# Where the weight splits stand in the aggregation loop of a two-layer graph kernel: one half in each of fourteen turns, or two in the turns with two edge products

## The chip, the cores and the metric

One core of a Trainium2 chip runs the whole program. The metric is device time in microseconds, the median of several executions. The engines are TensorE (PE; its weight loads are the rows PEld), VectorE (DVE), ScalarE (ACT), GpSimd (POOL) and SyncE (SP, which here only issues transfers).

## What is computed

Two graph layers stand one behind the other over 10000 nodes with 512 features and 5000 edges sorted by destination. Cut to what matters:

```python
# layer 1: H = X @ W, normalised messages, summed by destination
norm = dinv[src] * dinv[dst]
out = segment_sum(H[src] * norm[:, None], dst) + b
x = layernorm(x + leaky(out))
# layer 2: r = [x[src], x[dst], edge_attr] @ Wr.T + br
q = x @ Wq.T;  k = r @ Wk.T;  v = r @ Wv.T
attn = softmax of (q[dst] * k) over the edges of one destination
out = x + (segment_sum(v * attn, dst) @ Wo.T + bo)
x = layernorm(x + batchnorm(out))
```

The sum over a node's edges is taken before the product with W, so the first loop over edges works on the rows of x. The part `edge_attr @ Wr.T` of layer 2 needs nothing from layer 1 and is computed in the same loop.

## The kernel before

The program has four stages, each engine with its own instruction list: the prologue, which ends in the aggregation loop; the node stage (79 tiles of nodes); the edge stage (20 blocks of 256 edges); and the finish. All fp32 products are made from halves: an operand is rounded to a high part (`_hi`), the rest is the low part (`_lo`), and `product` (L207 to L209) adds the three products low*high, high*low and high*high. One product of a 128-row tile with a 512 x 512 weight is 12 such matmuls.

The **aggregation loop** runs over j = 0 to 20 (NB = 20) in the functions `sync_program`, `scalar_program`, `tensor_program` and `vector_program` of `prologue_stage`. Turn j handles two tiles of gathered rows, 2j and 2j+1: ScalarE scales them (`scale_rows`, L453), TensorE turns them (`turn_x`, L606), VectorE sums runs of equal destination with scans along the row (`scan`, four scans of L717 per tile), TensorE turns the sums of the turn before back (`turn_back`, L613), ScalarE scales and copies them (`sum_rows`, L459), and SyncE stores them in `sum_table`. In the profile the scaled tiles are `acc_x` (even) and `acc_xx` (odd), and the copied sums `sum_y` and `sum_xx`.

Beside this the loop fills TensorE with **edge products**: `edge_part(t)` for the tiles in `ahead(j)`. Those 26 tiles lie over 20 turns, so the turns 3, 6, 9, 13, 16 and 19 have two of them ("long turns") and the others one. Each needs `turn_ea` (L589), `high` on ScalarE (L442), `low` on VectorE (L709), the product, and `part_rows` on ScalarE (L447). `high` and `low` run one turn ahead.

The **weight splits** are the third thing in the loop. The 8 weights are 16 halves of 128 x 1024 elements, which SyncE loads into `over_lo` (named `rows_over_w_lo` in the profile). `weights_high(i)` on ScalarE (L437) rounds half i into `w_hi`, and `weights_low(i)` on VectorE (L705) subtracts that from the original into `w_lo`. Halves 0 and 1 are split before the loop. Turn j below LATER = 14 splits half j + 2, on both engines as the last thing of the turn. The node stage uses halves 2 and 3, the edge stage the others.

Every engine runs its list in order. The waits that matter here: `turn_x(t)` waits until `scan(t - 2)` is done (two PSUM banks in turn); `scan(t)` waits for `turn_x(t)`; `low(t)` waits for `high(t)`; `weights_low(i)` waits for `weights_high(i)`; `sum_rows(t)` waits for `turn_back(t)`, and for the store of `sum_rows(t - 2)`; the edge product of t waits for `low(t)`.

Of the kernel before, what the change touches and what calls it, by code (L numbers as in the profile page):

```python
# [40 lines left out]
NB = EP // BE  # L41
# [5 lines left out]
WR_EDGE, W0, WR_SRC, WR_DST, WQ, WK, WV, WO = range(8)  # L47
NW = 8
WH = K * D // 2
LATER = 2 * (NW - 1)  # L50
HOMES = 12


# [209 lines left out]
def prologue_stage(nc, g):  # L263
# [8 lines left out]
    with ExitStack() as ctx:  # L272
# [53 lines left out]
        def first_and_second(j):  # L326
            tiles = list(ahead(j)) if j <= NB else []
            return tiles[0:1], tiles[1:2]


    def sync_program(sp):
        def load_ea(t):
# [98 lines left out]
    def scalar_program(act):  # L431
# [7 lines left out]
        def high(t):  # L439
            act.wait_ge(ea_t, t + 1)  # L440
            wait(act, r_mm, t - R + 1)
            nc.scalar.copy(ea_hi[:, t % R, :, :], by_k(ps_ea[t % 2][:])).then_inc(ea_hi_ok, 1)  # L442
# [54 lines left out]
        for j in range(NB + 1):  # L497
            one, two = first_and_second(j)
            next_one, next_two = first_and_second(j + 1)
            if j == NB:  # L500
                first, second, third, fourth = ahead(j)
                part_rows(first)
                sum_rows(2 * j - 2)
                sum_rows(2 * j - 1)
                high(third)
                part_rows(second)
                high(fourth)
                part_rows(third)
                part_rows(fourth)
                continue  # L510
            scale_rows(2 * j + 2)
            scale_rows(2 * j + 3)
            for t in next_one:
                high(t)
            for t in one:
                part_rows(t)
            if j >= 1:
                sum_rows(2 * j - 2)
            for t in next_two:
                high(t)  # L520
            for t in two:
                part_rows(t)
            if j >= 1:
                sum_rows(2 * j - 1)
            if j < LATER:
                weights_high(j + 2)

    def gpsimd_program(pool):
        def rows_of(table, to, t, i):
# [162 lines left out]
    def vector_program(dve):  # L692
# [133 lines left out]
        for j in range(NB + 1):  # L826
            next_one, next_two = first_and_second(j + 1)
            if j == NB:
                for t in ahead(j)[2:]:
                    low(t)  # L830
                continue
            scan(2 * j)
            for t in next_one:
                low(t)
            scan(2 * j + 1)
            for t in next_two:
                low(t)
            if j < LATER:
                weights_low(j + 2)

    return sync_program, scalar_program, gpsimd_program, tensor_program, vector_program

# [1227 lines left out]
```

## Time and profile before

| | us |
|---|---|
| median of 3 runs | 1402.07 (1397.08 to 1403.12) |
| profiled execution | 1388.16 |
| its span in the trace | 1386.4 |
| PE busy in the span | 1311.5 (95%) |
| DVE busy in the span | 1090.0 (79%) |
| turns 0 to 20 of the loop, in the trace | 49 to 204 |

Times in the trace count from the span's start. "Busy" is the time in which an instruction of the engine ran; the bracket behind a row of the timeline is the idle time of that engine just before, and what ended it. Turn j begins on TensorE with the `acc_x` row of L606: turn 2 at 58.63, turn 3 at 70.96, turn 4 at 81.83, turn 5 at 86.75, turn 6 at 93.68, turn 7 at 101.69, turn 9 at 113.69, turn 12 at 136.87 and turn 17 at 171.59.

### The profile page before, as it was taken

The numbers are of one execution on the slowest core, as the hardware profiler recorded it, in microseconds if no ns is written. First come the engines' busy times: TensorE is split into PE (matmuls) and PEld (weight loads), VectorE is DVE, ScalarE is ACT, GpSimd is POOL, SyncE is SP. The second block draws the span as 40 slices with busy tenths as digits, with TensorE's granted clock in tenths as the row PEclk, the third lists the DMA queues.
The fourth block names the chain that finished last, engine by engine and source line by source line (L and its number), as shares of the span: only waits on it lengthen the run. The fifth ranks groups of instructions, "written<-read, shape, count | busy, mean of one in ns | idle before, by whom it ended". The sixth has DMA issues, their size and how long they took to land. (4 is left out here: it accounts for less than half of the span.)

```text
span 1386.4 us, 21971 instructions
## 1 busy us (share of the span) xinstructions
PE 1311.5 (95%) x6585; PEld 1056.3 (76%) x6585; DVE 1090.0 (79%) x2038; ACT 633.1 (46%) x1186; POOL 828.0 (60%) x762
## 2 busy tenths in 40 slices
PE   7888999999999799999999999999999999859997
PEld 6676878888888688888888888888888888634443
DVE  6476748999999525788888888888888888868887
ACT  3466646777777412223333223333222223247786
POOL 3455616676676534555656666666666665558885
PEclk9999999999999899999999999999999999879999
DMA  8698776778777433434444444444444444759955
GB/s 285 227 296 298 254 249 197 240 240 244 246 243 236 153 98 79 135 103 141 125 135 125 132 128 133 131 129 137 137 137 131 134 130 143 245 205 357 306 195 186
DMA packets 128302, 257.97 MB, mean 186 GB/s; under 512 B 21459, under 2 KB 21907, under 8 KB 128114
## 3 DMA queue, kind: packets, MB, share of 16 engines
q1 hardware_dynamic: 97490, 175.31, 38.0%
q0 software_dynamic: 29920, 80.38, 20.1%
q10 hardware_dynamic: 832, 1.57, 0.3%
q8 instruction: 27, 0.44, 0.1%
q14 instruction: 33, 0.27, 0.1%
HBM read 197.18 MB, written 73.60 MB: 195 GB/s over the span
## 5 line engine op out<-in xcount | busy, mean ns | idle before, releaser
L207 PE MATMUL ps<-w_lo,w_hi 128*128 128x512 f32 (+2 forms) x1140 | 415.0, 364 | 6.2 <-DVE w_lo L1456 3.4
L208 PE MATMUL ps<-w_hi,w_lo 128*128 128x512 f32 (+2 forms) x1140 | 409.6, 359 | 0.0
L209 PE MATMUL ps<-w_hi 128*128 128x512 f32 (+2 forms) x1140 | 409.3, 359 | 0.0
L207 PEld LDWEIGHTS ps<-w_lo,w_hi 128*128 128x128 f32 x1140 | 216.4, 190 | 38.6 <-DVE w_lo L1456 5.0
L209 PEld LDWEIGHTS ps<-w_hi 128*128 128x128 f32 x1140 | 216.3, 190 | 32.1
L208 PEld LDWEIGHTS ps<-w_hi,w_lo 128*128 128x128 f32 x1140 | 216.7, 190 | 29.8
L1240 POOL TENSOR_TENSOR acc_x<-acc_x,node_rows 128x512 f32<-128x512 f32 x72 | 116.0, 1611 | 79.0 <-DMA node_rows<-x_table 74.8
L906 POOL TENSOR_TENSOR node_y<-node_z,node_x 128x512 f32<-128x512 f32 x79 | 102.9, 1302 | 72.0 <-DVE node_agg L999 37.8
L207 PE MATMUL ps<-w_lo,agg_hi 128*128 128x512 f32 x316 | 132.0, 418 | 1.5 <-DVE agg_lo L970 1.5
L209 PE MATMUL ps<-w_hi,agg_hi 128*128 128x512 f32 x316 | 125.1, 396 | 0.0
L208 PE MATMUL ps<-w_hi,agg_lo 128*128 128x512 f32 x316 | 124.5, 394 | 0.0
L1442 DVE TENSOR_TENSOR_SCAN v_turned<-coef_all,carry,v_turned 128x256 f32<-128x256 f32 x76 | 112.4, 1534 | 0.7
L1200 POOL DMA_INDIRECT edge_rows<-x_table,edge_gather_idx x72 | 80.2, 1115 | 42.2 <-POOL edge_gather_idx L1196 28.5
L1894 POOL DMA_INDIRECT rows_over_w_lo<-msg_table,last_edge x79 | 79.8, 1010 | 22.1 <-issue 15.8
L1331 ACT CAST w_hi<-v_turned 128x1024 fp32r<-128x1024 f32 x17 | 17.9, 1051 | 159.4 <-DVE v_turned L1442 159.4
L1466 DVE TENSOR_TENSOR k_rows<-ps,bk_row 128x512 f32<-128x512 f32 x40 | 27.5, 690 | 72.5 <-PE ps L209 66.1
L1929 PE MATMUL ps<-rows_over_w_lo,ident 128*128 128x512 f32 x158 | 82.7, 605 | 1.6 <-POOL rows_over_w_lo L1900 1.5
L531 POOL DMA_INDIRECT node_sum<-in_x,edge_idx x40 | 47.0, 1175 | 60.8 <-ACT acc_x L453 36.8
L910 POOL DMA_INDIRECT node_sum<-sum_table,last_edge x75 | 73.0, 974 | 16.0 <-DVE node_agg L999 3.9
L926 ACT COPY node_z<-ps 128x512 f32<-128x512 f32 x79 | 46.4, 587 | 65.4 <-PE ps L209 51.3
L1354 ACT ACTIVATE v_turned<-ps,bv_col 128x256 f32<-128x256 f32 x76 | 29.9, 476 | 94.8 <-PE ps L209 94.8
L1223 POOL TENSOR_TENSOR k_rows<-k_rows,q_rows 128x512 f32<-128x512 f32 x38 | 49.2, 1297 | 40.0 <-DVE k_rows L1466 39.7
(262 smaller groups left out, 2935.3 us busy)
## 6 DMA issues: line engine op xcount, KB each, us to landing
node_x<-in_x SPq DMA_DIRECT2D x79, 256.0 KB
x_table<-node_x SPq DMA_DIRECT2D x79, 256.0 KB, 2.1
node_rows<-x_table SPq DMA_DIRECT2D x79, 256.0 KB
coef_all<-coef_table SPq DMA_DIRECT2D x38, 512.0 KB
edge_part<-part SPq DMA_DIRECT2D x40, 256.0 KB
out_dram<-rows_over_w_lo SPq DMA_DIRECT2D x40, 256.0 KB
node_x<-in_ea SPq DMA_DIRECT2D x38, 256.0 KB
msg_table<-dst_rows_and_msg SPq DMA_DIRECT2D x38, 256.0 KB
```

What stands on the lines that cost most here:

```text
L207: pe.matmul(to, left[0], right[1], start=first, stop=False, skip_group_check=onto)
L208: pe.matmul(to, left[1], right[0], start=False, stop=False, skip_group_check=onto)
L209: return pe.matmul(to, left[0], right[0], start=False, stop=last, skip_group_check=onto)
L531: return nc.gpsimd.indirect_dma_start(out=to, out_offset=None, in_=table, in_offset=at)
L906: nc.gpsimd.tensor_tensor(y[:, i % RY, :], z[:, i % 2, :], xr[:, i % RX, :], ALU.add).then_inc(y_ok, 1)
L910: nc.gpsimd.indirect_dma_start(out=rn[:, t % RS, :], out_offset=None, in_=g.sum_table, in_offset=bass.IndirectOffsetOnAxis(ap=g.last_edge[ ...
L1200: nc.gpsimd.indirect_dma_start(out=rows[:, q, o, :], out_offset=None, in_=g.x1_table, in_offset=bass.IndirectOffsetOnAxis(ap=at, axis=0)). ...
L1223: nc.gpsimd.tensor_tensor(k_rows[:, q, :], k_rows[:, q, :], q_rows[:, q, :], ALU.mult).then_inc(qk_ok, 1)
L1240: nc.gpsimd.tensor_tensor(g.acc_x[r, :], g.acc_x[r, :], node[r, q, :], ALU.add).then_inc(x_added, 1)
L1442: v.tensor_tensor_scan(vt[:, s, m, :], coef[:, m, 0, :], vt[:, s, m, :], carry[:, m:m + 1], ALU.mult, ALU.add).then_inc(scan_ok, 1)
L1894: nc.gpsimd.indirect_dma_start(out=u(k), out_offset=None, in_=g.msg_table, in_offset=bass.IndirectOffsetOnAxis(ap=g.last_edge[:, k:k + 1], ...
L1929: pe.matmul(bank(j), g.ident[:], u(j), start=False, stop=True).then_inc(sum_ok, 1)
```

## The change

`LATER` goes, and a function `splits(j)` says which halves a turn splits. Turns 0 and 1 still split one half each (2 and 3). The twelve others (4 to 15) go to the six long turns, two in each: 4 and 5 in turn 3, 6 and 7 in turn 6, and so on to 14 and 15 in turn 19. The first half of a turn's list now stands early: on ScalarE behind `high(next_one)` and ahead of `part_rows`, on VectorE between `low(next_one)` and `scan(2j + 1)`. The second stands at the turn's end, as before. The transfers, the numbers of instructions and the buffers stay as they are.

```diff
-LATER = 2 * (NW - 1)
...
+        long_turns = [j for j in range(NB) if len(ahead(j)) == 2]
+
+        def splits(j):
+            if j < 2:
+                return [j + 2]
+            n, later = len(long_turns), 2 * NW - 4
+            if j not in long_turns:
+                return []
+            i = long_turns.index(j)
+            return list(range(4 + i * later // n, 4 + (i + 1) * later // n))
...
@@ scalar_program
             for t in next_one:
                 high(t)
+            for i in splits(j)[:1]:
+                weights_high(i)
             for t in one:
                 part_rows(t)
...
                 sum_rows(2 * j - 1)
-            if j < LATER:
-                weights_high(j + 2)
+            for i in splits(j)[1:]:
+                weights_high(i)
@@ vector_program
             scan(2 * j)
             for t in next_one:
                 low(t)
+            for i in splits(j)[:1]:
+                weights_low(i)
             scan(2 * j + 1)
             for t in next_two:
                 low(t)
-            if j < LATER:
-                weights_low(j + 2)
+            for i in splits(j)[1:]:
+                weights_low(i)
```

ScalarE in turns 0 and 1, before. L437 is `weights_high`, L453 `scale_rows`, L442 `high`, L447 `part_rows`, L459 `sum_rows`:

```order
L442 CAST ea_hi<-ps 128x512
L447 COPY part<-ps 128x512
L437 CAST w_hi<-rows_over_w_lo 128x1024
L453 ACTIVATE acc_x<-node_sum,dinv_src 128x512
L453 ACTIVATE acc_xx<-node_sum,dinv_src 128x512
L442 CAST ea_hi<-ps 128x512
L447 COPY part<-ps 128x512
L459 ACTIVATE sum_y<-ps,dinv_dst 128x512
L459 ACTIVATE sum_xx<-ps,dinv_dst 128x512
L437 CAST w_hi<-rows_over_w_lo 128x1024
```

The same place with the change, where ten lines more of code make L447 `weights_high`, L463 `scale_rows`, L452 `high`, L457 `part_rows` and L469 `sum_rows`:

```order
L452 CAST ea_hi<-ps 128x512
L447 CAST w_hi<-rows_over_w_lo 128x1024
L457 COPY part<-ps 128x512
L463 ACTIVATE acc_x<-node_sum,dinv_src 128x512
L463 ACTIVATE acc_xx<-node_sum,dinv_src 128x512
L452 CAST ea_hi<-ps 128x512
L447 CAST w_hi<-rows_over_w_lo 128x1024
L457 COPY part<-ps 128x512
L469 ACTIVATE sum_y<-ps,dinv_dst 128x512
L469 ACTIVATE sum_xx<-ps,dinv_dst 128x512
```

The rounding has moved ahead of the part copy and, in turn 1, ahead of both sums.

VectorE in turns 3 and 4, before. The rows of L717 are the scans (four to a tile), L709 is `low`, L705 `weights_low`:

```order
L717 SCALAR_TENSOR_TENSOR node_x<-goes_on,node_x,ps 128x128 x4
L709 TENSOR_TENSOR ea_lo<-ps,ea_hi 128x512
L717 SCALAR_TENSOR_TENSOR node_x<-goes_on,node_x,ps 128x128 x4
L705 TENSOR_TENSOR w_lo<-rows_over_w_lo,w_hi 128x1024
L717 SCALAR_TENSOR_TENSOR node_x<-goes_on,node_x,ps 128x128 x4
L709 TENSOR_TENSOR ea_lo<-ps,ea_hi 128x512
L717 SCALAR_TENSOR_TENSOR node_x<-goes_on,node_x,ps 128x128 x4
L705 TENSOR_TENSOR w_lo<-rows_over_w_lo,w_hi 128x1024
```

The same turns with the change (L729 the scans, L721 `low`, L717 `weights_low`), and the first scans of turn 5, which now follow those of turn 4 with nothing between:

```order
L729 SCALAR_TENSOR_TENSOR node_x<-goes_on,node_x,ps 128x128 x4
L721 TENSOR_TENSOR ea_lo<-ps,ea_hi 128x512
L717 TENSOR_TENSOR w_lo<-rows_over_w_lo,w_hi 128x1024
L729 SCALAR_TENSOR_TENSOR node_x<-goes_on,node_x,ps 128x128 x4
L717 TENSOR_TENSOR w_lo<-rows_over_w_lo,w_hi 128x1024
L729 SCALAR_TENSOR_TENSOR node_x<-goes_on,node_x,ps 128x128 x4
L721 TENSOR_TENSOR ea_lo<-ps,ea_hi 128x512
L729 SCALAR_TENSOR_TENSOR node_x<-goes_on,node_x,ps 128x128 x8
```

One subtraction stands between the two scans of the long turn, one at its end, and turn 4 has none.

## Rows read from the trace of the kernel before

**Rows 1.** The page, part 1: busy time, share of the span, instructions.
```profile
PE 1311.5 (95%) x6585; PEld 1056.3 (76%) x6585; DVE 1090.0 (79%) x2038; ACT 633.1 (46%) x1186; POOL 828.0 (60%) x762
```

**Rows 2.** Windows: stretch, length, busy per engine (instructions), granted PE clock, DMA share, GB/s.
```profile
49.00:204.40 155.40, 137.04 (x796) 116.11 (x796) 96.37 (x208) 93.87 (x153) 77.17 (x76) 0.98 0.81 268
```

**Rows 3.** Waits of PE, 58.6 to 204.4 us: total, times, longest.
```profile
PE ps L606 <- DVE node_x L717: 15.5, 11, 3.2
```

**Rows 4.** Timeline of PE, 58 to 157 us: start, length, what [idle before, releaser].
```profile
62.47 1.08 PE L606 MATMUL ps<-ident,acc_xx 128*128 128x128 f32 x4 [3.24 <-DVE node_x L717]
...
70.96 0.63 PE L606 MATMUL ps<-ident,acc_x 128*128 128x128 f32 x4 [1.74 <-DVE node_x L717]
73.04 1.09 PE L606 MATMUL ps<-ident,acc_xx 128*128 128x128 f32 x4 [1.46 <-DVE node_x L717]
...
88.70 0.63 PE L606 MATMUL ps<-ident,acc_xx 128*128 128x128 f32 x4 [1.34 <-issue]
...
103.77 0.63 PE L606 MATMUL ps<-ident,acc_xx 128*128 128x128 f32 x4 [1.45 <-DVE node_x L717]
...
115.35 0.63 PE L606 MATMUL ps<-ident,acc_xx 128*128 128x128 f32 x4 [1.06 <-DVE node_x L717]
...
125.03 0.63 PE L606 MATMUL ps<-ident,acc_xx 128*128 128x128 f32 x4 [1.46 <-DVE node_x L717]
...
136.87 0.63 PE L606 MATMUL ps<-ident,acc_x 128*128 128x128 f32 x4 [1.30 <-DVE node_x L717]
138.95 0.63 PE L606 MATMUL ps<-ident,acc_xx 128*128 128x128 f32 x4 [1.46 <-DVE node_x L717]
...
151.62 0.60 PE L606 MATMUL ps<-ident,acc_x 128*128 128x128 f32 x4
...
156.56 0.60 PE L606 MATMUL ps<-ident,acc_x 128*128 128x128 f32 x4
```

**Rows 5.** Groups by line, 0 to 420 us: busy, mean ns of one, idle before.
```profile
L705 DVE TENSOR_TENSOR w_lo<-rows_over_w_lo,w_hi 128x1024 fp32r<-128x1024 f32 x16 | 19.5, 1223 | 25.4 <-ACT w_hi L437 22.0 <-issue 3.4
...
L437 ACT CAST w_hi<-rows_over_w_lo 128x1024 fp32r<-128x1024 f32 x16 | 16.8, 1049 | 1.6 <-DMA rows_over_w_lo<-in_weights 1.6
```

**Rows 6.** Timeline of DVE, turns 1, 2, 5, 6 and 8.
```profile
60.74 1.58 DVE L717 TENSOR_TENSOR_SCAN node_x<-goes_on,node_x,ps 128x128 f32<-128x128 bf16 x4
68.08 1.23 DVE L705 TENSOR_TENSOR w_lo<-rows_over_w_lo,w_hi 128x1024 fp32r<-128x1024 f32 x1 [5.76 <-ACT w_hi L437]
69.23 1.59 DVE L717 TENSOR_TENSOR_SCAN node_x<-goes_on,node_x,ps 128x128 f32<-128x128 bf16 x4
...
98.81 1.23 DVE L705 TENSOR_TENSOR w_lo<-rows_over_w_lo,w_hi 128x1024 fp32r<-128x1024 f32 x1 [0.83 <-ACT w_hi L437]
...
102.04 1.58 DVE L717 TENSOR_TENSOR_SCAN node_x<-goes_on,node_x,ps 128x128 f32<-128x128 bf16 x4
...
118.55 0.69 DVE L709 TENSOR_TENSOR ea_lo<-ps,ea_hi 128x512 fp32r<-128x512 f32 x1 [3.35 <-ACT ea_hi L442]
```

**Rows 7.** Timeline of ACT, turns 1, 3, 5, 8 and 15.
```profile
66.43 0.69 ACT L459 ACTIVATE sum_xx<-ps,dinv_dst 128x512 f32<-128x512 f32 x1 [2.17 <-remote]
...
80.36 0.69 ACT L459 ACTIVATE sum_y<-ps,dinv_dst 128x512 f32<-128x512 f32 x1 [1.39 <-remote]
...
95.33 0.59 ACT L447 COPY part<-ps 128x512 f32<-128x512 f32 x1 [4.71 <-remote]
...
117.35 0.69 ACT L459 ACTIVATE sum_y<-ps,dinv_dst 128x512 f32<-128x512 f32 x1 [2.26 <-remote]
...
165.86 0.59 ACT L447 COPY part<-ps 128x512 f32<-128x512 f32 x1 [5.45 <-remote]
```

**Rows 8.** Windows in turn 3, columns as in rows 2.
```profile
73.00:76.50 3.50, 3.46 (x13) 3.15 (x14) 3.50 (x7) 1.77 (x3) 2.89 (x3) 0.55 0.88 286
```

**Rows 9.** Timeline of POOL: a gather of turn 6, and the first after the loop.
```profile
103.67 2.00 POOL L531 DMA_INDIRECT dinv_src<-dinv_table,edge_idx  x1 [0.31 <-issue]
...
198.51 0.94 POOL L581 DMA_INDIRECT node_sum<-sum_table,last_edge  x1 [24.84 <-DMA sum_table<-sum_xx]
```

## The prediction, made before the changed kernel ran

> **What bounds the kernel now.** I read the page's busy shares first: PE is busy 95% of the span, DVE 79%, ACT 46% [rows 1]. Then the stretch that the change touches. The aggregation loop takes 155.4 us, and PE is busy in 137.0 of them, ACT in 93.9, DVE in 96.4 [rows 2]. So TensorE bounds the loop, and whatever it does not lose to a wait cannot be won here. The waits of PE name one cause: 15.5 us in 11 waits of `turn_x` for a scan [rows 3]. Nothing else in the loop holds it for long. That is the ceiling of any reordering of ScalarE and VectorE: 15.5 us, 1.1% of the kernel.
>
> The timeline tells when these waits come [rows 4]. A short turn without a wait takes 156.56 - 151.62 = 4.94 us. There are waits of 3.24 in turn 2, 1.74 and 1.46 in turn 3, 1.34 in turn 5, 1.45 in turn 7, 1.06 in turn 9, 1.46 in turn 10, 1.30 and 1.46 in turn 12. The reader should see why. A split at a turn's end starts on ACT only when the last `sum_rows` is done, takes 1.05 us there and 1.22 us on DVE [rows 5], and both scans of the next turn stand behind it on DVE. At the end of a short turn's TensorE work the chain to come is 0.70 (`sum_rows`) + 1.05 + 1.22, then 1.58 + 0.67 + 1.58 for scan, `low`, scan: 6.8 us. The second `turn_x` of the turn after next comes 4.94 + 0.44 = 5.4 us after the same point. The difference, 1.4 us, is the wait of most turns. If the next turn is long (8 us) the wait vanishes; so it is with turns 4, 8 and 14.
>
> After the loop the chain is short: the last `turn_back`, `sum_rows`, its store, and the gather at 198.51 for which POOL had waited 24.84 us [rows 9]. Whatever TensorE wins before turn 20 moves this end, and the stages behind it, by as much.
>
> **The change, part by part.** The work is the same: 14 roundings and 14 subtractions in the loop. Only their places move.
>
> *Turns 0 and 1.* Their one half now stands early. In turn 0 the subtraction sits between `low(11)` and `scan(1)`. The high half is ready at about 51.7 + 1.0, so `scan(1)` ends near 55.4 instead of 53.9, and turn 1's second `turn_x` starts 1.5 us late. In turn 1 the subtraction waits for a rounding that starts after `high(12)` at 60.1 and ends at 61.1; `scan(3)`, at 60.74 before [rows 6], starts at 62.3, and the wait of 3.24 us in turn 2 ends 1.5 us later. This is the same delay, not a second one: +1.5 us. Against it, the split of turn 1 at 68.08, which DVE reached only after 5.76 us of waiting, is gone, and with it what held `scan(4)` at 69.23 [rows 6]. ACT had stood until 66.43 on a cause that the trace calls remote [rows 7]; I take it to stay. `scale_rows(6)` then runs 1.0 us earlier, `scan(4)` is done in time, `low(13)` starts at 68.9 and `scan(5)` ends at 71.0, where it ended at 72.9. So turn 3's second `turn_x` comes at about 71.2 instead of 73.04: -1.8 us net, the +1.5 paid.
>
> *The clock in turn 3.* From 73.0 to 76.5 the granted clock was 0.55, near 1.2 GHz, behind two waits of 1.74 and 1.46 us [rows 4, 8]; the same work takes 3.7 us in turn 12 and took 5.15 here. If the waits go, that is up to -1.5 us. I can't tell whether they go far enough, so it is worth 0 to -1.5.
>
> *Turns 3 to 5.* The second half of turn 3 stands at its end as before, so turn 5 keeps its wait of 1.34 us [rows 4]. It also decides how much of the gain arrives: `sum_rows(4)` started at 80.36 after 1.39 us on a remote cause [rows 7]. If that is the landing of a store, it moves by 0.4 us only and turn 5 gains 1.1; if it moves with the turn, turn 5 has all 3.3. I take -2.0.
>
> *Turn 7.* Turn 5 has no split now. But ACT stood 4.71 us before the part copy at 95.33 [rows 7], and `low(18)` and the scans of turn 6 hang on it. The split of turn 5 at 98.81 [rows 6] goes, the first of turn 6 comes between its scans: `high(19)` ends near 99.5, rounding to 100.5, subtraction to 101.7, `scan(13)` to 103.3, where it ended at 103.6. The wait only changes its cause. -0.4.
>
> *Turns 9 to 12.* No split in turns 7 and 8, so turn 9's wait of 1.06 us goes. Yet the second edge product of turn 9 needs `low(22)`, which ran at 118.55 after `high(22)`, held by the `sum_rows` at 117.35 (2.26 us, remote) [rows 6, 7]; the product started at 119.4. The gain stays in front of it. Turn 10 keeps most of its 1.46, as the two splits of turn 9 now surround `scan(19)`: -0.3 for both. No split in turns 10, 11 and 12. There ACT is held in `sum_rows(19)` until 132.3, so `scan(23)` still ends only near 136.7 instead of 138.8: -1.4 of the 2.76 us in turn 12 [rows 4].
>
> *Turns 15 to 18.* Before, no split was left here. Now turn 16 has two, and ACT stood 5.45 us until 165.86 [rows 7]. The rounding starts at 169.7 after `high(33)`, the subtraction ends at 171.9, `scan(33)` at 173.4; TensorE, at 172.17 before, waits for it: +1.4. The second split then delays `scan(35)` to 178.7, which leaves +1.2 over both turns. The splits of turn 19 lie beside 16 us of edge products that nobody waits behind: 0.
>
> Sum: -2.0 - 0.4 - 0.3 - 1.4 + 1.2 = **-2.9 us**. The profiled execution of 1388.16 us would be 1385.3. The median of the runs lies 13.9 us above that execution; I take the difference over to it: 1402.07 - 2.9, about **1399 us**.
>
> *A gather beside a subtraction.* A POOL gather takes 0.94 us [rows 9]. The one at 103.67, issued 0.05 us behind a subtraction of a weight half, took 2.00 [rows 9]; the same was seen twice more. That costs nothing, as POOL has half the loop free (77 of 155 us [rows 2]) and gathers four tiles ahead. The Trainium skill, page "SBUF — State Buffer", section "Who interferes with whom", says that a VectorE instruction with two SBUF inputs holds up GpSimd only where that one reads SBUF, and infers that descriptor generation under a `tensor_tensor` is not held. The row speaks against that inference. By either, the sum stays as it is; only a tight gather would be worth more or less.
>
> **The rivals.** *The waits all go (A).* If the remote waits of ACT move with the work, or are not there in the other layout of the code, then turn 5 has 3.3, turn 7 1.45, turns 9 and 10 2.5, turn 12 2.76 us, and turns 17 and 18 lose nothing: -10.0, 1392 us. For it: DVE has 59 us to spare in the loop. Against it: five such waits in rows 7, four of them right where the gain should come.
>
> *The wait only changes its turn (B).* Every long turn still has a split at its end, whose price by the working above, 1.4 us, falls in turn j+2: turns 5, 8, 11, 15, 18. That is five waits for the seven after turn 4 before: -1.5 with the rest at zero, 1400.5. It is near my forecast and inside its noise.
>
> *Slower: the early half delays the second scan (C).* `scan(2j + 1)` now stands behind 1.05 us on ACT and 1.22 on DVE in turns 0, 1, 3, 6, 9, 13, 16 and 19. It costs from the point at which `high(next_one)` ends later than 3.8 us before the next turn's second `turn_x`. By the rows this is so in turns 0 and 1, and in 6, 9 and 16, where ACT is late. If ACT stays late by its remote waits and turns 3 and 12 win nothing, that is 1.5 + 0.8 + 0.5 + 2.2 = +5, 1407 us. For it: three of the eight places are late by the trace. Against it: the split that goes from the turn before gives back nearly as much.
>
> *It doesn't do what it says (D).* The order of instructions shows the halves where the words put them, so this has no chance of its own.
>
> **How the numbers follow.** Forecast (-2.9, own range -6 to 0) 0.5; B 0.2; A 0.17; C 0.13. About 0.5% (7 us) is what a measurement of this kernel can tell from no change; the three runs before span 6 us. A passes that line mostly: faster 0.16. C at +5 passes it only with a run's scatter on top: slower 0.05. Same 0.79. The range for 8 in 10: the terms' lower ends sum to -10, the upper to +5, and a median scatters by some 3 us; leaving a tenth out at each side gives 1392.5 to 1405.5.
>
> **What would show it.** In the changed trace: the second `turn_x` of turn 1 about 1.5 us late; the waits of turn 3 near zero, and its granted clock full where rows 8 had 0.55; a wait of about 1.3 in turn 5 still there; turn 12 below 1.5 in all; turn 17 with a wait of 1 to 1.5 that was not there. PE's waits for scans in the loop fall from 15.5 to some 12 us, and the first gather after the loop comes near 195.6. If that gather stands at 190, A is right; if later than 198.5, C. A difference in the node or edge stage longer than 1 us each would be none of this, and would make the sum wrong.

## The result, and the profile after

| | us |
|---|---|
| before, median of 10 runs beside the changed kernel | 1398.64 (1397.08 to 1403.12) |
| changed kernel, median of 10 runs | 1391.28 (1387.60 to 1394.65) |
| ratio, with its 95% interval | 0.994 (0.9925 to 0.9954) |
| profiled execution of the changed kernel, and its span | 1390.45, 1388.7 |

The change makes the kernel 0.6% faster, by 7.4 us where -2.9 was forecast. The median lies 1.2 us below the lower end of the range. A second comparison gave 0.995 (0.9932 to 0.9968). The forecast started from 1402.07, the median of three runs; the ten runs beside the changed kernel put the kernel before at 1398.64.

Set beside the trace of before, the trace of after doesn't show this gain at all. The page has the same busy time [rows 1]; the columns are as there:

```profile
PE 1310.5 (94%) x6585; PEld 1056.0 (76%) x6585; DVE 1089.1 (78%) x2038; ACT 632.9 (46%) x1186; POOL 827.5 (60%) x762
```

The loop (columns as in rows 2) is one microsecond shorter than in rows 2, and the granted clock in turn 3 is as low as in rows 8:

```profile
72.00:76.00 4.00, 3.67 (x14) 3.31 (x15) 2.16 (x6) 3.65 (x7) 0.54 (x1) 0.57 0.93 319
49.00:203.40 154.40, 135.25 (x796) 114.92 (x796) 97.95 (x209) 93.64 (x153) 75.98 (x76) 0.99 0.81 270
```

Waits of PE from 49 to 205 us (total, times, longest); the two rows together are 18.1 us. The trace of before has 17.0 in the same window, the 15.5 of rows 3 and the row shown below them here:

```profile
PE ps L618 <- DVE node_x L729: 13.7, 11, 3.3
PE ps L618 <- issue: 4.4, 4, 2.8
```
```profile
PE ps L606 <- issue: 1.5, 2, 1.3
```

And the timeline of PE that answers to rows 4 (`turn_x` is now L618; the scans L729). The rows are the waits of turns 1, 2, 3, 5, 7, 10, 13 and 17:

```profile
55.62 0.63 PE L618 MATMUL ps<-ident,acc_xx 128*128 128x128 f32 x4 [1.61 <-DVE node_x L729]
...
63.48 0.63 PE L618 MATMUL ps<-ident,acc_xx 128*128 128x128 f32 x4 [2.75 <-issue]
...
72.33 1.09 PE L618 MATMUL ps<-ident,acc_xx 128*128 128x128 f32 x4 [3.27 <-DVE node_x L729]
...
88.11 0.63 PE L618 MATMUL ps<-ident,acc_xx 128*128 128x128 f32 x4 [1.33 <-DVE node_x L729]
...
103.23 0.63 PE L618 MATMUL ps<-ident,acc_xx 128*128 128x128 f32 x4 [1.48 <-DVE node_x L729]
...
123.03 0.63 PE L618 MATMUL ps<-ident,acc_xx 128*128 128x128 f32 x4 [0.93 <-DVE node_x L729]
...
141.95 0.63 PE L618 MATMUL ps<-ident,acc_xx 128*128 128x128 f32 x4 [2.00 <-DVE node_x L729]
...
171.27 0.63 PE L618 MATMUL ps<-ident,acc_xx 128*128 128x128 f32 x4 [1.27 <-DVE node_x L729]
```

The first gather after the loop starts one microsecond earlier than in rows 9:

```profile
197.50 0.94 POOL L593 DMA_INDIRECT node_sum<-sum_table,last_edge  x1 [25.81 <-DMA sum_table<-sum_xx]
```

So two profiled executions, 1388.16 and 1390.45 us, differ by +2.3, while the medians differ by -7.4. One of the two executions isn't like its kernel's other runs. The first question for the chip was therefore which, and where the difference lies.

### The profile page after: what moved, and what is told of

It is laid out like the page before. It is cut to its first block and busy times, and to the rows that moved or that the text cites. A ratio compares the mean times of both kernels' runs of the same rounds, so it can differ in the third digit from the quotient of the medians.

```text
span 1388.7 us, 21971 instructions
## 1 busy us (share of the span) xinstructions
PE 1310.5 (94%) x6585; PEld 1056.0 (76%) x6585; DVE 1089.1 (78%) x2038; ACT 632.9 (46%) x1186; POOL 827.5 (60%) x762
## 5 line engine op out<-in xcount | busy, mean ns | idle before, releaser
L208 PEld LDWEIGHTS ps<-w_hi 128*128 128x128 f32 x1140 | 216.4, 190 | 32.1
L206 PE MATMUL ps<-w_lo,agg_hi 128*128 128x512 f32 x316 | 132.0, 418 | 1.5 <-DVE agg_lo L984 1.5
```

Source lines behind the costliest of these rows:

```text
L206: pe.matmul(to, left[0], right[1], start=first, stop=False, skip_group_check=onto)
L208: return pe.matmul(to, left[0], right[0], start=False, stop=last, skip_group_check=onto)
```

## The experiments

**Before and after once more, and the change in two parts.** The first kernel is the one before, unchanged. The third gets only the early places of turns 0 and 1; the fourth only the new turns of the other twelve halves, with turns 0 and 1 as before. On ScalarE (the same on VectorE):

```diff
@@ change, early in turns 0 and 1 only @@
             if j < 2:
                 return [j + 2]
...
+            return []
...
-            for i in splits(j)[1:]:
+            for i in ([j + 2] if 2 <= j < 2 * NW - 2 else []):
                 weights_high(i)
@@ change, the twelve later halves only @@
-            for i in splits(j)[:1]:
+            for i in (splits(j)[:1] if j >= 2 else []):
...
-            for i in splits(j)[1:]:
+            for i in (splits(j)[1:] if j >= 2 else splits(j)):
```

> The kernel before, instruction for instruction (only a constant is written in another way). The loop theory, that the change gains about 1 us by the trace and that the rest of the measured 7 us is the scatter of executions or of placements: a ratio that may lie off 1.000 by up to 0.5%. The rival, that the gain of 0.6% is real: ratio 1.000 within 0.15%, with the end of the aggregation loop (first node matmul) at 205 us and PE's waits for scans near 15 us. A second question is whether a profiled execution of this kernel is 1388 us again or lies near the 1398 us of the other executions; if near 1398, the trace shown before was an unusual execution, and the new one shows where 10 us more are.

> The changed kernel again. Both theories must give 0.994 within its interval (0.9925 to 0.9954) if the difference belongs to the program; if it belonged to the chip or the day, the ratio would move to between 0.997 and 1.003. Loop end near 204 us.

> Only turns 0 and 1 have their half early; turns 2 to 13 split one half at their end as before. By my working the second turn_x of turn 1 comes 1.5 us late, and turn 3 is won back by 1.8: net 0 to -3 us, ratio 0.998 to 1.000. If the gain of 0.6% comes from this part, the ratio is 0.994 to 0.996 and the next part shows nothing.

> Only the twelve later halves go to the long turns; turns 0 and 1 split at their end as before. By my working turns 7 to 12 win 2 us and turn 17 loses 1.2: ratio 0.999. If the gain of 0.6% comes from this part, it is 0.994 to 0.996. PE should wait in turns 5, 8, 11, 15, 18 (two after a long turn) and no longer in 7, 9, 10 and 12.

Measured: before against itself 1.0004 (0.9989 to 1.0019), 1400.49 us; the change 0.995 (0.9932 to 0.9968), 1391.11; turns 0 and 1 alone 0.9965 (0.9948 to 0.9983); the twelve alone 0.9969 (0.9958 to 0.9979). The gain is real, and its two parts add up within their intervals. Both gave more than my working had for them (0.998 to 1.000, and 0.999). In the trace of the twelve alone, PE no longer waits in turn 9, but the waits of turns 7, 10 and 12 that I had expected to go are still there (1.46, 1.47 and 1.08 us).

The new trace of before has a span of 1400.4 us instead of 1386.4. Its first row below is turns 8 to 13, the next two are turns 9 and 13 (columns as in rows 2):

```profile
111.47:162.84 51.37, 42.23 (x226) 35.39 (x225) 30.28 (x64) 29.69 (x48) 25.18 (x26) 0.87 0.74 248
119.85:131.65 11.80, 10.44 (x45) 8.59 (x46) 7.24 (x16) 5.21 (x9) 6.39 (x7) 0.71 0.89 313
151.44:162.84 11.40, 10.40 (x44) 8.60 (x45) 7.24 (x16) 5.21 (x9) 6.39 (x7) 0.72 0.77 252
```

In the trace on which the forecast rests, the same six turns, with the same code, ran in 43.3 us at full clock:

```profile
108.31:151.62 43.31, 37.20 (x227) 31.52 (x225) 30.28 (x63) 29.25 (x47) 26.55 (x26) 1.00 0.87 284
```

Eight of the 14 us between the two executions lie in these six turns. The timelines of the new trace show how. ScalarE first (`part_rows`, `sum_rows` twice, the rounding of a half, `scale_rows`), then VectorE (the subtraction, a scan), then TensorE (the two `turn_x` of turn 9):

```profile
114.25 0.59 ACT L447 COPY part<-ps 128x512 f32<-128x512 f32 x1 [5.38 <-remote]
114.73 0.70 ACT L459 ACTIVATE sum_y<-ps,dinv_dst 128x512 f32<-128x512 f32 x1
115.31 0.69 ACT L459 ACTIVATE sum_xx<-ps,dinv_dst 128x512 f32<-128x512 f32 x1
115.88 1.06 ACT L437 CAST w_hi<-rows_over_w_lo 128x1024 fp32r<-128x1024 f32 x1
116.82 0.74 ACT L453 ACTIVATE acc_x<-node_sum,dinv_src 128x512 f32<-128x512 f32 x1
...
116.97 1.22 DVE L705 TENSOR_TENSOR w_lo<-rows_over_w_lo,w_hi 128x1024 fp32r<-128x1024 f32 x1 [5.08 <-ACT w_hi L437]
118.11 1.59 DVE L717 TENSOR_TENSOR_SCAN node_x<-goes_on,node_x,ps 128x128 f32<-128x128 bf16 x4
...
119.85 0.73 PE L606 MATMUL ps<-ident,acc_x 128*128 128x128 f32 x4 [2.67 <-DVE node_x L717]
121.94 1.09 PE L606 MATMUL ps<-ident,acc_xx 128*128 128x128 f32 x4 [1.36 <-DVE node_x L717]
```

ScalarE stands 5.38 us before a part copy. Behind it come two `sum_rows` and the rounding; the subtraction has waited 5.08 us on VectorE for that rounding, and the scan stands behind the subtraction. TensorE waits 2.67 us for this scan and 1.36 for the next, and then its granted clock falls: the transposes of `acc_xx` take 1.09 us in place of 0.63, and turn 9 as a whole has 0.71 of the full clock. The same happens in turns 3 and 13 (0.74 and 0.72; turn 13 is the last of the three rows of windows).

**Which turn? One half-turn moved, or all pushed together.** Three kernels set the halves in other turns. The first is the change with nothing early; in the second only the halves of turns 2, 8 and 12 move by one turn; the third puts the twelve into the turns ahead of the long ones.

```diff
@@ change, all at the turn's end @@
-            for i in splits(j)[:1]:
-                weights_high(i)
...
-            for i in splits(j)[1:]:
+            for i in splits(j):
@@ before, three halves moved on by one turn @@
+        def splits(j):
+            return {2: [], 3: [4, 5], 8: [], 9: [10, 11], 12: [], 13: [14, 15]}.get(j, [j + 2] if j < LATER else [])
@@ before, the reverse of the change @@
+            return {0: [2], 1: [3], 2: [4, 5], 5: [6, 7], 8: [8, 9], 12: [10, 11], 15: [12, 13], 18: [14, 15]}.get(j, [])
```

> The change without its early places: the halves stand in the same turns (one each in turns 0 and 1, two each in turns 3, 6, 9, 13, 16 and 19), but all at the turn's end. Theory 'the turn before': what the change wins comes from the splits that leave the turns ahead of a long turn, so that TensorE no longer waits at the head of a long turn and its granted clock stays up; the early place is worth something in turns 0 and 1 alone. Then the time is that of the run that moved only the twelve later halves, 0.997 of before (1395 us). Rival 'early place': the gain of the twelve comes from the half that now stands between the scans, and is lost here: 1.000 (1399.5).

> The kernel before with three halves moved by one turn: those of turns 2, 8 and 12 go to the ends of turns 3, 9 and 13, which then hold two each; all else as before. Theory 'the turn before': these three splits stand ahead of the three long turns in which the median-like execution of the kernel before showed a granted clock of 0.71 to 0.73; without them 0.997 (1395 us) and no such stretch. Rival 'every turn alike': one split costs the same 0.5 us wherever it stands at the end of a turn, and three moved ones change nothing: 1.000 (1399.5).

> The reverse of the change: the twelve later halves stand two at a time at the ends of the turns ahead of the long ones (2, 5, 8, 12, 15, 18), turns 0 and 1 keep theirs. Theory 'the turn before': the wait ahead of each long turn grows by 2.3 us of splitting, and the clock falls in several of them: 1.003 to 1.008 of before (1404 to 1411 us). Rival 'fewer turns hold a split': eight turns with a split in place of fourteen, as in the run that moved the twelve into the long turns, so 0.997 as there.

Measured: 1.0022 (1.0009 to 1.0035), 0.9964 (0.9944 to 0.9983) and 0.9976 (0.9956 to 0.9996). The first goes against my theory: without the early places the change is slower than before. It differs from the kernel with the twelve alone (0.9969) only in the place of six halves inside their turns, so that place is worth some 0.5%. The second came near the 0.997 that the theory had for it, but with the clock still at 0.93 in turns 8 to 13, where the theory had it up. The third goes against the theory, since the reverse of the change should have been slower and is faster. "The turn ahead of a long one" is not what costs.

**Turns 8 and 12, and turns 7 and 11.** My theory named turns 8 and 12. The trace above speaks for 7 and 11: the rounding at 115.88 is that of turn 7, late. I had miscounted, and both pairs were tried, each against the kernel before, with the two halves put at the end of turn 19; and the late halves of turns 7 and 11 were put into the change.

```diff
@@ before, without turns 8 and 12 @@
+            ends = list(range(8)) + [9, 10, 11, 13, 19, 19]
+            return [i + 2 for i, turn in enumerate(ends) if turn == j]
@@ before, without turns 7 and 11 @@
+            ends = list(range(7)) + [8, 9, 10, 12, 13, 19, 19]
@@ change, with late halves in turns 7 and 11 @@
+        early = {0: [2], 1: [3], 3: [4], 6: [6], 16: [12], 19: [14]}
+        late = {3: [5], 6: [7], 7: [8], 9: [9], 11: [10], 13: [11], 16: [13], 19: [15]}
```

> The kernel before without a split in turns 8 and 12, the turns ahead of long turns 9 and 13; the two splits too many go to the end of turn 19, everything stays at a turn's end. Theory 'turns 8 to 13': the run of before close to its median took 51.3 us from the start of turn 8 to that of turn 14, the lucky one on which the forecast was made 43.3, and kernels with the change's layout there 41.4 to 44.1; the difference are the two waits and the low clock at the head of turns 9 and 13, each fed by the split of the turn ahead. Without these two splits: 43 to 46 us for the stretch, no wait over 1.5 us at the head of turn 9 or 13, and 0.995 to 0.997 of before. Rival 'it is the number of splits in the stretch': two of six fewer give back a third, 48 us, 0.998 to 0.999, with the clock still low in one of the two turns.

> The kernel before without a split in turns 7 and 11; all else stays at a turn's end and the two splits too many go to the end of turn 19. Only the turns differ from the run without those of turns 8 and 12. Theory 'two turns on': the split at the end of turn j stands behind that turn's late sum_rows and in front of the scan for which TensorE waits in turn j + 2, so turns 9 and 13 pay for 7 and 11. Then the wait at the head of turns 9 and 13 falls from 2.7 + 1.5 to at most 1.5 us in all, the clock stays up there, the stretch from turn 8 to 14 takes 42 to 46 us instead of 50 to 51, and the time is 0.994 to 0.997. Rival 'no single split': the stall of ScalarE alone makes the wait, whichever split stands behind it: 49 to 51 us, 0.999 to 1.001, as in the run before.

> The change with one half of turn 9 moved to the end of turn 7 and one half of turn 13 to the end of turn 11 (turns 9 and 13 keep one at their end). Theory 'two turns on': waits over 3 us and a low clock at the head of turns 9 and 13 come back, the stretch from turn 8 to 14 takes 48 us or more instead of 41.4 to 44.1, and the time goes to 0.998 to 1.001 of before. Rival: turns 9 and 13 are spared for another reason (fewer splits in all before them): the time stays at 0.995.

Measured: without 8 and 12 1.0002 (0.9987 to 1.0018), with turns 8 to 13 in 51.3 us and turn 9 as slow as before; without 7 and 11 0.9971 (0.9951 to 0.9991), with 45.1 us. PE's `turn_x` of turn 9 in the one and the other:

```profile
118.61 0.63 PE L610 MATMUL ps<-ident,acc_x 128*128 128x128 f32 x4 [2.17 <-DVE node_x L721]
120.69 1.08 PE L610 MATMUL ps<-ident,acc_xx 128*128 128x128 f32 x4 [1.46 <-DVE node_x L721]
```
```profile
116.35 0.60 PE L610 MATMUL ps<-ident,acc_x 128*128 128x128 f32 x4
119.51 0.63 PE L610 MATMUL ps<-ident,acc_xx 128*128 128x128 f32 x4 [2.56 <-DVE node_x L721]
```

So in these traces these two splits are worth 5 to 6 us of turns 8 to 13, and the pair beside them nothing (the trace gives some 4 us back in turns 14 to 18). But a wait is left in turn 9, and putting halves back at these places in the change did not undo it: 0.995 (0.993 to 0.9971), turns 8 to 13 in 46.3 us. The prices of single turns don't add up to the whole.

**Which place in the turn?** All fourteen halves stay in turns 0 to 13, but stand early (behind `high(next_one)` and `low(next_one)`); then only the roundings do, with VectorE's subtractions at the turn's end as before; and the kernel before ran once more for its trace alone.

```diff
@@ before, all fourteen early @@
+        def splits(j):
+            return [j + 2] if j < 2 * NW - 2 else []
...
+            for i in splits(j)[:1]:
+                weights_high(i)
...
+            for i in splits(j)[:1]:
+                weights_low(i)
@@ all fourteen early, with VectorE's subtractions at the turn's end @@
-            for i in splits(j)[:1]:
-                weights_low(i)
             scan(2 * j + 1)
...
-            for i in splits(j)[1:]:
+            for i in splits(j):
+                weights_low(i)
```

> One half in each of turns 0 to 13 as before, but each in the early place between the two scans: no half is moved to another turn. Theory 'late place': what costs is the split between a turn's last sum_rows and the next turn's first scan; with none there the waits of TensorE shrink, and this has at least the gain of the change: 0.993 to 0.995. Rival 'turn': the gain of the twelve halves comes from their turns (the long ones); in short turns the early split only delays the second scan, as it did in turn 1 of the change by 1.5 us, so that only the gain of turns 0 and 1 is left: 0.9965 to 1.000.

> The kernel before with ScalarE's rounding of each half in the early place, VectorE's subtraction still at the turn's end. Theory 'VectorE behind ScalarE': the harm of the late place is that the subtraction can't start before a rounding that stands behind the last sum_rows (VectorE waited 4.6 to 7.5 us ahead of some subtractions), with the scans behind it. With the high half long ready, VectorE starts the subtraction at once, and the time is most of the way to all early: 0.993 to 0.995. Rival 'VectorE's own time': 1.22 us between the last scan and the next is what costs: 0.998 to 1.000.

> The kernel before once more, for its trace alone: how long the stretch from turn 8 to turn 14 takes in another execution. The executions so far have 43.3 us (profiled execution of 1388 us), and 51.3, 50.2 and 52.2 in the same layout of that stretch. Theory 'lucky trace': around 50 us with a low clock in turns 9 and 13, in an execution of some 1400 us. Rival 'it swings evenly': 43 us as likely as 51.

Measured: all early 0.9922 (0.9902 to 0.9942), 1388.76 us; only the roundings early 0.9911 (0.9881 to 0.994), 1389.51 us beside 1403.56. Nothing changes its turn, and the gain is at least that of the change, whose medians are 1391.28 and 1391.11 us (the intervals overlap, and the kernels didn't run side by side). With only the roundings early VectorE's 1.22 us still stand between a turn's last scan and the next, so they are not what costs. The repeated trace of before had a span of 1401.9 us, and 49.8 in turns 8 to 13. The idle time of VectorE ahead of the subtractions shows where the chain stood. These are its rows from 49 to 200 us (busy, mean ns | idle before) in the new trace of before, in the one behind the forecast, in the changed kernel, and with only the roundings early:

```profile
L705 DVE TENSOR_TENSOR w_lo<-rows_over_w_lo,w_hi 128x1024 fp32r<-128x1024 f32 x14 | 17.1, 1222 | 38.9 <-ACT w_hi L437 36.9 <-issue 2.0
```
```profile
L705 DVE TENSOR_TENSOR w_lo<-rows_over_w_lo,w_hi 128x1024 fp32r<-128x1024 f32 x14 | 17.1, 1223 | 24.2 <-ACT w_hi L437 22.0 <-issue 2.2
```
```profile
L717 DVE TENSOR_TENSOR w_lo<-rows_over_w_lo,w_hi 128x1024 fp32r<-128x1024 f32 x14 | 17.1, 1225 | 11.6 <-ACT w_hi L447 7.6 <-issue 3.9
```
```profile
L709 DVE TENSOR_TENSOR w_lo<-rows_over_w_lo,w_hi 128x1024 fp32r<-128x1024 f32 x14 | 16.9, 1206 | 0.0
```

ScalarE still stands on the same remote causes in that last kernel, once for 6.5 us; it matters less, since no scan hangs on a rounding behind it. VectorE idles as long in all, 59 us where the two later traces of before have 63 and 54: the idle time has moved from the subtractions to `low` and the scans (45.0 and 14.1 us, where the new trace of before has 23.2 and 0.5). What fell is TensorE's wait for scans, to 12.7 us, where those two have 18.4 and 21.4. The move also takes 1.05 us out from between ScalarE's last `sum_rows` and the next turn's `scale_rows`; no run separates that from what the subtraction gains. Its turns 8 to 13 and its whole loop ran at the full clock:

```profile
ACT part L449 <- remote: 21.0, 4, 6.5
```
```profile
106.10:147.50 41.40, 37.12 (x227) 31.46 (x225) 31.60 (x64) 27.73 (x44) 27.10 (x26) 1.00 0.88 300
49.00:203.00 154.00, 135.22 (x796) 113.22 (x796) 97.55 (x210) 94.05 (x154) 78.29 (x76) 1.00 0.80 271
```

**Better places, and the change with its roundings early.** Two kernels look for the best layout. One has the change's first halves early and the rest in turns 18 to 20, of them three in turn 20. The other has one half early in each of turns 3 to 13 and in turn 19, and two in turn 20. The third is the change with both roundings of a long turn early.

```diff
@@ change, the rest to the end of the loop @@
+        early = {0: [2], 1: [3], 3: [4], 6: [5], 9: [6], 13: [7], 16: [8], 19: [10]}
+        late = {18: [9], 19: [11, 12]}
@@ change, none in turns 0 to 2 @@
+        early = {3: [2], 4: [3], 5: [4], 6: [5], 7: [6], 8: [7], 9: [8], 10: [9], 11: [10], 12: [11], 13: [12], 19: [13]}
@@ change, both roundings early @@
-            for i in splits(j)[:1]:
+            for i in splits(j):
                 weights_high(i)
...
-            for i in splits(j)[1:]:
-                weights_high(i)
```

> The change, with only its early half left in long turns 3, 6, 9, 13 and 16, and the remaining halves in turns 18 and 19 and in the last turn, where VectorE and ScalarE stand idle for some 12 us. The second halves at the ends of turns 3, 6, 9, 13 and 16 are what the change still pays in turns 5, 8, 11, 15 and 18 (waits of 1.33, 0.51, 0.66, 0.51 and 0.25 us in its trace). Theory: these waits go and the stretch from turn 8 to 14 stays at some 41 us: 0.990 to 0.993 of before (1386 to 1390 us), a little faster than the change. Rival: the change's gain was complete already, and the halves in the last turn push the start of the next stage: 0.995 to 0.998.

> One half in the early place of each of turns 3 to 13 and 19, two in the last turn, none in turns 0 to 2. The version with all fourteen halves early in turns 0 to 13 gave 0.992 and still waits 1.6 us in turn 1 and 3.2 in turn 2, in which two splits stand in front of a scan. Theory: without them these waits shrink by 3 us: 0.990 of before (1386 us). Rival: turns 1 and 2 wait for the first gathers and scans anyway, and nothing changes: 0.992.

> The change with both roundings of a long turn in the early place on ScalarE; VectorE's subtractions stay where the change has them, one early and one at the turn's end. Theory 'VectorE behind ScalarE': the change still let VectorE stand 11.6 to 15.1 us ahead of its subtractions between 49 and 200 us; this falls below 4 us, and the time goes from 0.994 to the 0.991 to 0.992 that the kernel before reached with its roundings early. Rival: in the long turns ScalarE has no room, two roundings of 1.05 us in a row ahead of the part copy only move the wait, and the time stays at 0.994 to 0.995.

Measured: 0.9924 (0.99 to 0.9948), 0.9914 (0.9887 to 0.9941) and 0.9947 (0.9927 to 0.9967). The first two can't be told from all fourteen early. The second got its 0.9914 in spite of one wait of 8.1 us in turn 2 of its trace, which I had expected to shrink; its median of 1391.30 us is that of the change, and its ratio is lower because the kernel before took 1403.56 beside it. The third missed: VectorE's idle time fell to 1.9 us as expected, and its loop was some 2 us shorter than the change's in the traces, but the expected 0.991 to 0.992 lies outside the interval, and 0.9947 is what the rival had (0.994 to 0.995). Once the change stands, taking away the rest of this idle time gave no gain that the runs can tell.

```profile
L715 DVE TENSOR_TENSOR w_lo<-rows_over_w_lo,w_hi 128x1024 fp32r<-128x1024 f32 x14 | 17.0, 1215 | 1.9 <-issue 1.5 <-ACT w_hi L447 0.3
```

**All traces side by side.** Ratios are to before; the times are from the start of a turn on TensorE to that of another, the idle time is VectorE's ahead of the subtractions from 49 to 200 us (12 or 13 of the fourteen lie in this window where halves stand in turns 19 or 20). The "160 waits" are an experiment of the last section.

| kernel | ratio | idle ahead of subtractions | turns 0 to 3 | turns 8 to 13 | turns 14 to 18 | turns 0 to 18 | clock there |
|---|---|---|---|---|---|---|---|
| before, trace of the forecast | | 24.2 | 32.6 | 43.3 | 31.0 | 133.4 | 0.97 |
| before, again | 1.0004 | 38.9 | 33.0 | 51.3 | 30.5 | 141.7 | 0.92 |
| before, third trace | | 37.1 | 34.0 | 49.8 | 31.6 | 142.3 | 0.94 |
| before with 160 waits | 1.0015 | 40.4 | 34.6 | 52.2 | 31.2 | 145.0 | 0.92 |
| without turns 8, 12 | 1.0002 | 38.5 | 32.9 | 51.3 | 31.1 | 141.7 | 0.93 |
| change, nothing early | 1.0022 | 32.7 | 34.4 | 44.4 | 38.8 | 145.3 | 0.94 |
| three halves moved | 0.9964 | 32.4 | 33.4 | 47.5 | 32.9 | 141.0 | 0.93 |
| reverse of the change | 0.9976 | 11.4 | 33.3 | 44.3 | 34.0 | 138.8 | 0.94 |
| early in turns 0, 1 | 0.9965 | 26.2 | 29.3 | 50.2 | 31.6 | 139.0 | 0.98 |
| the twelve only | 0.9969 | 21.6 | 32.8 | 41.6 | 35.5 | 136.5 | 0.96 |
| without turns 7, 11 | 0.9971 | 24.2 | 34.3 | 45.1 | 34.9 | 141.4 | 0.95 |
| change, late 7 and 11 | 0.995 | 32.2 | 31.7 | 46.3 | 34.2 | 138.9 | 0.96 |
| change | 0.994 | 11.6 | 32.0 | 41.4 | 32.4 | 132.4 | 0.99 |
| change, second trace | 0.995 | 15.1 | 28.8 | 44.1 | 32.1 | 132.8 | 0.97 |
| change, roundings early | 0.9947 | 1.9 | 30.5 | 43.7 | 30.9 | 130.3 | 0.97 |
| all fourteen early | 0.9922 | 3.6 | 30.6 | 42.6 | 30.7 | 129.8 | 0.97 |
| halves in turns 18 to 20 | 0.9924 | 4.5 | 28.9 | 43.9 | 32.3 | 132.0 | 0.99 |
| early in turns 3 to 13 | 0.9914 | 3.1 | 33.1 | 44.8 | 31.1 | 134.4 | 0.95 |
| only roundings early | 0.9911 | 0.0 | 29.5 | 41.4 | 33.3 | 130.8 | 1.00 |

The reader should see three things. The first row is the odd one among all the traces of its own code: 133.4 us, where the others have 141.7 and 142.3, and 145.0 with the 160 waits. Of the five kernels that let VectorE stand under 5 us, four have the lowest ratios of all; the fifth is the change with its roundings early. And the idle time is not all: the reverse of the change stands 11.4 us and reaches only 0.9976, with two subtractions of 1.22 us in a row ahead of a scan (whether that is the reason wasn't tried), and the change with late halves in turns 7 and 11 stands 32.2 and keeps 0.995.

## Why the prediction was wrong

It said 1399 (1392.5 to 1405.5), "the same" (within some 0.5%) at 0.79, and the time was 1391.28. Of the 7.9 us between forecast and result, 3.4 are the base: 1402.07 was the median of three runs, and ten give 1398.64. The other 4.5 are the gain, -7.4 where -2.9 was forecast. Its own steps, in order:

**What bounds the loop: right.** The node and edge stages give nothing: from the first transpose of the node stage to the end of the span the three traces before have 1181.2, 1182.8 and 1188.0 us, the two after 1184.6 and 1182.5. The bound of 1 us that the prediction set on these stages was too narrow, since the same program scatters by 7.

**"The median of the runs lies 13.9 us above that execution; I take the difference over to it": the step that failed.** It takes those 13.9 us to be none of the loop's business, and costs each edit in an execution (1388.16 us) that came out faster than each of the 111 later runs of the same kernel, the fastest of which took 1390.38. In the two other traces of before, the loop's turns 0 to 18 are 8.3 and 8.9 us longer than in it: VectorE's idle time ahead of the subtractions is 37 to 39 us, not 24, and TensorE's clock is low in turns 9 and 13 too. Against those traces the change wins 9 to 10 us in the loop, which agrees with the medians (-7.4 and -8.4 us) within the traces' scatter. Why this one execution was spared the long stalls, and whether others are now and then, stays open.

**Turns 0 and 1, +1.5, and turns 3 to 5, -2.0: the delay right, the gain too small.** The second `turn_x` of turn 1 waited 1.61 us (55.62 above), as said. Turn 3 is not near zero in the first trace (3.27 us, clock 0.57 from 72 to 76 us), but it is better in the second: turns 0 to 3 took 32.0 and 28.8 us, against 32.6, 33.0 and 34.0 before. The two early places alone are worth 0.35% or 5 us by the runs; the sum had at most 3.5, the -2.0 and the clock's -1.5.

**Turns 5 and 7: right for turn 5, open for turn 7.** Turn 5 kept its wait (1.33 us, and 1.01 and 1.46 in the second trace of the change). That of turn 7 stayed at 1.48 in the first trace, as "the wait only changes its cause" had it, but is nearly gone in the second:

```profile
101.61 0.63 PE L618 MATMUL ps<-ident,acc_xx 128*128 128x128 f32 x4 [0.28 <-DVE node_x L729]
```

**Turns 9 to 12, -1.7: the size wrong, the largest miss.** In the trace of the forecast there was little more to win: turns 8 to 13 took 43.3 us, in the change 41.4 and 44.1, and -1.7 fits the first of these. Where the clock falls, the same code takes 50 to 51 us, so that against these traces the term is near -8. I had read the five remote waits of ScalarE as a bound on the gain ("four of them right where the gain should come"). Such stalls do stay; but with the kernel before a rounding and a subtraction stood behind them, and the stall became a wait of TensorE and a low clock through just these. That chain was in the rows at hand (5.76 us ahead of the subtraction at 68.08 [rows 6]; 22.0 us in all [rows 5]), and I priced it once, in turn 3.

**Turns 15 to 18, +1.2: right.** Turn 17 has the new wait (1.27 us); turns 14 to 18 took 32.4 and 32.1 us against 31.0, 30.5 and 31.6.

**The list of waits.** It leaves out three that stand in the same trace of before: 0.69 us in turn 11, 1.33 in turn 15 and 0.37 in turn 18. PE's waits for scans did fall as forecast, from 15.5 to 12.1 in the same window, but those put down to "issue" rose from 1.5 to 4.4, so that the sum hardly moved.

**The rivals.** A (-10, "the waits all go") came nearest in size, at 0.17, but not in what it says: the waits did not all go, 18.1 us are left in the first trace of the change. B named turns 5, 8, 11, 15 and 18. In the first trace of the change waits do stand there (1.33, 0.51, 0.66, 0.51, 0.25 us), but as large ones stand in turns 10, 13, 14 and 17 too, so its pattern isn't borne out. By its own rows it comes to -2.4 and not -1.5: the seven waits over 1 us behind turn 4 sum to 9.4, five of 1.4 to 7.0. C, that the early half makes it slower, is refuted: of the kernels with halves early none is slower than before, and the change without them is (1.0022). **The first gather** came at 197.50 us, between the 195.6 forecast and C's 198.5, and so told nothing: in the two later traces of before it stands at 209.87 and 206.82. **A gather beside a subtraction** is read too far: the slow gather reads its offsets `edge_idx` from SBUF as well, so the row can't say whether this read is held or the making of descriptors.

## What to carry to other kernels

One profiled execution is not the kernel: put its time beside the runs' range first, and if it lies below it, as here, its waits tell too little of what the other runs lose. Where a background step runs on two engines one behind the other, ask what stands in front of its first half and behind its second: here moving fourteen roundings of 1.05 us ahead of the part copy, in no other turn and with nothing else changed, was worth 0.9%, as much as the best of the layouts that moved halves to other turns. A wait of TensorE that the clock answers costs more than itself: 4.0 us of waits in turn 9 came with 2.8 us more of work at the low clock.

## What the hardware showed that was not expected

**The clock behind a wait.** Turn 9 of the second trace of before took 11.80 us at 0.71 of the full clock, behind waits of 2.67 and 1.36 us; the same turn of the change, with no wait, 7.68 us at 1.00:

```profile
113.82:121.50 7.68, 7.68 (x46) 6.59 (x45) 4.23 (x8) 5.50 (x10) 3.62 (x5) 1.00 0.94 327
```

Of the 4.1 us between the two, 1.36 are the second wait and 2.8 the clock (10.44 us busy, not 7.68). The level is that of 1.2 GHz: a set of four transposes takes 1.09 us, not 0.60. Not every such wait is answered. Turn 2 of the change ran at 1.00 behind its 2.75 us, and turn 12 of the first trace of before at 1.00 with waits of 1.30 and 1.46 us, while turn 5 of the change's second trace ran at 0.80 with 1.01 and 1.46. What decides it was not worked out.

**A gather that starts within a subtraction.** In the first trace of before four gathers started 0.05, 0.12, 0.39 and 0.79 us behind the start of a subtraction of a weight half and took 2.00, 1.90, 1.65 and 1.24 us. Each ended 2.0 us behind the subtraction's start, some 0.8 us behind its end, whenever it had begun; beside none a gather took 0.94 to 1.24. No wait of PE in the loop is put down to GpSimd, so this cost nothing here.

**Stalls whose cause stays open.** In every trace ScalarE stood 3 to 10 times for 2 to 7.3 us on a cause that the profile calls remote, most often ahead of a part copy. One case was followed up. In the second trace of before the update of the semaphore that counts finished products came at 98.76 us for a product that had ended at 95.24, and six other updates of TensorE within 0.4 us behind it. The long stalls fall near the same tiles in most kernels. One kernel tried whether they hang on the place in TensorE's list:

```diff
+        for _ in range(160):
+            pe.wait_ge(const_ok, 1)
         pe.wait_ge(const_ok, TABLES)
```

> The kernel before with 160 satisfied waits ahead of TensorE's first instruction, which change nothing but the count of instructions ahead of the loop. Every execution so far shows ACT standing some 5 us before the part copies of about tiles 11, 16, 19, 24 and 29, because the semaphore updates of matmuls long ended come late. Theory 'place in TensorE's program': they are some 315 of its recorded instructions apart, so 160 more of them shift the stalls by half a distance, to about tiles 9, 13, 17, 22 and 27. Rival 'tied to the tile or to the time' (its store, its gather, the due date of a load): the stalls stay at the part copies of tiles 11, 16, 20, 24 and 29. Time: 0.997 to 1.003, by where the stalls fall.

Measured: 1.0015 (0.9992 to 1.0039). The part copies behind a stall, in before and with the 160 waits:

```profile
65.96 0.59 ACT L447 COPY part<-ps 128x512 f32<-128x512 f32 x1 [5.16 <-remote]
...
98.79 0.59 ACT L447 COPY part<-ps 128x512 f32<-128x512 f32 x1 [5.42 <-remote]
...
114.25 0.59 ACT L447 COPY part<-ps 128x512 f32<-128x512 f32 x1 [5.38 <-remote]
...
145.85 0.59 ACT L447 COPY part<-ps 128x512 f32<-128x512 f32 x1 [5.42 <-remote]
```
```profile
69.94 0.59 ACT L447 COPY part<-ps 128x512 f32<-128x512 f32 x1 [6.54 <-remote]
...
102.20 0.59 ACT L447 COPY part<-ps 128x512 f32<-128x512 f32 x1 [4.45 <-remote]
...
117.81 0.59 ACT L447 COPY part<-ps 128x512 f32<-128x512 f32 x1 [5.52 <-remote]
...
149.90 0.59 ACT L447 COPY part<-ps 128x512 f32<-128x512 f32 x1 [5.54 <-remote]
```

These stalls move by 3.4 to 4.1 us, later, as the loop itself starts 1.8 us later, and by at most one tile; a fifth, at 175.64, moves by 5.8. The first theory expected half a distance earlier. So they don't depend on the number of instructions ahead in this way, and what they do depend on wasn't found.
